# The skip bias of the second row pair, added by POOL in SBUF instead of by TensorE

**Trace summary.** How to read it: one execution, slowest core, us unless ns; L and a number is a source line. 1 busy time by engine, 2 the same in 40 slices (tenths; PEclk the granted TensorE clock), 3 DMA queues, 4 the chain that set the end, 5 groups by cost and what they waited for, 6 DMA issues and landing times.

```text
span 884.9 us, 17675 instructions
## 1 busy us (share of the span) xinstructions
PE 844.1 (95%) x6415; PEld 798.1 (90%) x6415; DVE 792.9 (90%) x1852; ACT 540.9 (61%) x1152; POOL 600.7 (68%) x508
## 2 busy tenths in 40 slices
PE   0899999999999999999999999999999999999993
PEld 0799999999999999999999999999999999999983
DVE  4688889999999899899999998999999989999982
ACT  1566766666666666666666666666666666666620
POOL 4655647777677677776777777767767777677455
PEclk9999999999999999999999999999999999999997
DMA  7345555566666666676666667676677666667554
GB/s 201 138 143 193 196 161 182 171 208 186 181 199 188 189 191 183 204 196 183 196 195 198 191 185 212 192 184 203 198 189 194 188 206 193 186 206 194 142 95 51
DMA packets 74323, 161.34 MB, mean 182 GB/s; under 512 B 14057, under 2 KB 39772, under 8 KB 74236
## 3 DMA queue, kind: packets, MB, share of 16 engines
q1 hardware_dynamic: 44186, 109.74, 38.8%
q0 software_dynamic: 28352, 48.89, 24.1%
q10 hardware_dynamic: 1698, 1.58, 0.6%
HBM read 98.29 MB, written 64.30 MB: 184 GB/s over the span
## 4 chain that ended last, share of the span: by engine, by line
PE 87%; DVE 4%; issue 2%; POOL 2%; DMA 1%; ACT 1%; ACTq 0%; DVEq 0%; SPq 0%; POOLq 0%
PE ps_y L1165 20%; PE ps_y L1170 10%; PE ps_kv L1180 9%; PE ps_hT L1153 9%; PE ps_y L1172 5%; PE ps_kv L1202 5%; PE ps_kv L1185 5%; PE ps_q L1180 5%; PE ps_sums L1211 5%; PE ps_hT_edge L1125 4%; PE ps_q L1185 3%; PE ps_kv L1205 2%; PE ps_e L1143 2%; PE ps_q L1190 1%; PE ps_kv L1194 1%
## 5 line engine op out<-in xcount | busy, mean ns | idle before, releaser
L520 POOL DMA_INDIRECT x_edge<-in_x,tile_rows x196 | 205.4, 1048 | 179.6 <-PE ps_e L1143 125.9
L647 ACT ACTIVATE normed<-x_in,shift,rstd 128x256 f32<-128x256 f32 x391 | 221.5, 591 | 0.0
L1165 PE MATMUL ps_y<-w_qs_high,hT_high 128*128 128x256 f32 (+1 forms) x782 | 218.5, 302 | 0.0
L1165 PE MATMUL ps_y<-w_qs_low,hT_high 128*128 128x256 f32 (+1 forms) x782 | 202.4, 281 | 0.0
L534 POOL DMA_INDIRECT out_rows<-final,tile_rows x98 | 160.3, 1636 | 34.3 <-issue 20.7
L868 DVE TENSOR_TENSOR hT_low<-ps_hT,hT_high 128x512 fp32r<-128x512 f32 x196 | 133.7, 682 | 31.8 <-ACT hT_high L667 30.8
L1170 PE MATMUL ps_y<-w_qs_high,hT_low 128*128 128x256 f32 (+1 forms) x782 | 155.6, 280 | 0.0
L512 POOL TENSOR_TENSOR rstd<-var_eps,minus_half 128x6 f32<-128x6 f32 x98 | 133.0, 1357 | 31.0 <-DVE var_eps L890 25.9
L1165 PEld LDWEIGHTS ps_y<-w_qs_high,hT_high 128*128 128x128 f32 (+1 forms) x782 | 147.8, 189 | 0.0
L1165 PEld LDWEIGHTS ps_y<-w_qs_low,hT_high 128*128 128x128 f32 (+1 forms) x782 | 147.7, 189 | 0.0
L905 DVE TENSOR_TENSOR x_in<-ps_y,x_in 128x512 f32<-128x512 f32 x196 | 133.1, 679 | 13.5 <-PE ps_y L1172 12.0
(11 more groups left out here) (160 smaller groups left out, 1786.1 us busy)
## 6 DMA issues: line engine op xcount, KB each, us to landing
x_in<-in_x SPq DMA_DIRECT2D x97, 512.0 KB, 6.1
out_rows<-x_in SPq DMA_DIRECT2D x97, 512.0 KB, 3.1
dst_row<-dst_table SPq DMA_DIRECT2D x98, 64.0 KB, 5.2
x_edge<-in_x,tile_rows POOLq DMA_INDIRECT x196
e_in<-in_edge_attr,tile_rows POOLq DMA_INDIRECT x98
out_rows<-final,tile_rows POOLq DMA_INDIRECT x98
final<-dst_table SPq DMA_DIRECT2D x7, 56.0 KB
x_in<-in_x SPq DMA_DIRECT2D x1, 336.0 KB, 5.8
```

The source lines that it names most:

```text
L520: pool.indirect_dma_start(out=to, out_offset=None, in_=table[:, :], in_offset=bass.IndirectOffsetOnAxis(ap=tile_rows[:, n, k:k + 1], axis= ...
L647: done = act.activation(normed[0:p, j, :], x_in[n % XR][0:p, j, :], ACT.Relu, scale=rstd[r][0:p, 2 + j:3 + j], bias=shift[r][0:p, 2 + j:3 ...
L1165: pe.matmul(at, hT[pair][:, k, c, 0:p], w_qs[part][:, c, D:2 * D], start=c == 0 and part == 0, stop=False)
```

**Timings so far.**

| what | before |
|---|---|
| time, median of 3 runs | 888.47 us (886.58 to 889.02) |
| the profiled execution: its time, its span | 886.92 us, 884.9 us |
| PE busy | 844.1 us (95%), 6415 instructions |
| DVE busy | 792.9 us (90%) |
| ACT busy | 540.9 us (61%) |
| POOL busy | 600.7 us (68%), 508 instructions |
| PE in the chain that ended last | 87% |

**Computes.**

```python
h = jnp.maximum(_layernorm(x, axis=-1), 0.0)
# inside the layer, on h:
q = (h @ Wq + bq).reshape(n, H, C)
k = (h @ Wk + bk).reshape(n, H, C)
v = (h @ Wv + bv).reshape(n, H, C)
...
alpha = jnp.sum(q[dst] * (k[src] + e), axis=-1) / jnp.sqrt(jnp.float32(C))
# softmax of alpha over the edges of one destination, then
out = jax.ops.segment_sum((v[src] + e) * alpha[:, :, None], dst, num_segments=n)
out = out.reshape(n, HC) + h @ Ws + bs
# result
x + out
```

**Change tried.** For the second pair (row tiles 2 and 3) TensorE's bias product is left out. `bs` is loaded once onto all partitions. POOL adds it to the two row tiles in `x_in`, after ACT has normalised them (it reads the same rows) and before DVE adds `ps_y`. POOL's new instruction for step n+1 stands in its step n, after `rstd_of` and ahead of the scatter.

```diff
+        bs_all = sb("bs_all", [P, D])
...
+            def add_skip_bias(n):
+
+                p, tiles = nodes(n == FULL)
+                pool.wait_ge(s_normed[1], n + 1)
+                rows = x_in[n % XR][0:p, 2:tiles, :]
+                pool.tensor_tensor(rows, rows, bs_all[0:p, :].unsqueeze(1).to_broadcast([p, tiles - 2, D]), ALU.add).then_inc(s_x_bs, 1)
+
...
                     gather(n + AHEAD)
                 if n + AHEAD - 1 < TILES:
                     rstd_of(n + AHEAD - 1)
+                if n == 0:
+                    pool.wait_ge(s_bs, 16)
+                    add_skip_bias(0)
+                if n + 1 < TILES:
+                    add_skip_bias(n + 1)
                 for m in weighed_in(n - 1):
...
+            act.dma_start(bs_all[:, :], bs[:].partition_broadcast(P)).then_inc(s_bs, 16)
...
                 dve.wait_ge(s_mm[pair], n + 1)
+                if pair:
+                    dve.wait_ge(s_x_bs, n + 1)
...
+                    in_x = pair == 1
                     for c in range(KC):
-                        pe.matmul(at, hT_low[pair][:, k, c, 0:p], w_qs[0][:, c, D:2 * D],
-                                  start=False, stop=False)
-                    done = pe.matmul(at, ones2[:, 0:p], bias2[:, 2 * D:3 * D], start=False, stop=True)
+                        done = pe.matmul(at, hT_low[pair][:, k, c, 0:p], w_qs[0][:, c, D:2 * D],
+                                         start=False, stop=in_x and c == KC - 1)
+                    if not in_x:
+                        done = pe.matmul(at, ones2[:, 0:p], bias2[:, 2 * D:3 * D], start=False, stop=True)
```

More of the change, by code:

```diff
@@ L316, in build @@
         s_y = sem2("y_pair_ready")
+        s_bs = sem("skip_bias_loaded")
+        s_x_bs = sem("x_with_skip_bias")
         s_k = sem("k_ready")
```

**Predicted.** TensorE was taken to bound the kernel before, a POOL-DVE-ACT loop the changed one. 12 steps at 9.8 us and 86 at 11.6 make 1116, less 6, against 816 now: about 295 us more, 1183 us, range 1130 to 1235.

**Outcome.** The kernel now needs 28.8% more time.

The changed kernel takes 1143.61 us, the median of 4 runs (1141.24 to 1143.77), against 887.88 us for the kernel before, run beside it. The ratio is 1.2877, 95% interval 1.2855 to 1.2899: slower by 256 us. The profiled execution spans 1142.0 us, against 884.9.

A forecast was written before the change was run, and what follows sets the result against it.

The forecast's parts named there:

- The loop binds in nearly every step: POOL waits for ACT's next step, ACT for DVE, DVE for POOL's rstd: once around per step, 11.6 us against 8.30.
- The turn is 11.6 us: Once around POOL, DVE and ACT: add 1.36, scatter 1.64, gathers 3.69, rstd 1.36, shift to ACT's fourth tile 2.76, hand-overs 0.8.
- hand-overs: Five passes from one engine to another within a turn, 0.1 to 0.3 us each, together 0.8 us.
- 86 steps take this turn: All steps after the first 12, at 11.6 us each, make 998 us; the 98 steps took about 816 before.
- the end gives back 6 us: In the last steps gathers fall away, which takes some 6 us off the 1116 us of all steps.
- The first 12 steps, without a scatter, take 9.8 us: The steps at the kernel's start have no scatter, so each was to take about 9.8 us.
- The removed products are worth 26 us: 195 bias products taken from TensorE, about 0.13 us each by its 844.1 us over 6415 instructions, some 26 us.
- the other side: POOL runs far enough ahead, the loop does not bind, the saved products bring 862 us; chance of faster 0.03.
- TensorE's clock may fall in its new gaps: TensorE waits inside the loop; if its clock falls in those gaps, the time goes above the forecast's sum.

**Why the prediction was right.**

Forecast: slower, 1183 us, 1130 to 1235. Measured: 1143.61 us, slower, inside the range, 39 us under the point.

**The main cause.** POOL's queue was given a wait for ACT's normalised rows of the next step, ahead of the scatter, the gathers and the rstd that ACT needs before it can begin the step after. That closes a loop through POOL, DVE and ACT with one turn per step. The shown numbers: with nothing but this wait put into the kernel before, it took 1079.59 us instead of 886.51; with the same add moved to POOL's next step, where its rows are ready, the changed kernel took 917.28 instead of 1143.61.

**The loop binds in nearly every step.** Right. DVE waited for rstd 96 times of 98 (276.4 us), POOL for the normalised rows 282.8 us.

**The turn is 11.6 us.** It was 11.33. Terms, forecast and measured: add 1.36 and 1.26; scatter 1.64 and 1.65; gathers 3.69 and 3.66; rstd 1.36 and 1.37; from the start of DVE's shift to the end of ACT's last row tile 2.76 and 2.75; hand-overs 0.8 and 0.63. Only the two terms without a row of their own were clearly off, the add and the hand-overs, and together they are the 0.27 us. The Trainium skill, "GPSIMD Engine Reference", section "Elementwise — side-by-side cycle accounting", gives 4497 ns for POOL's add of 2048 float32 values per partition; my estimate from that page, a quarter for 512 values, would be 1.12 us, and the trace's 1264 ns lies between that and my 1.36.

**86 steps take this turn, against 8.33 us each before (816 us over 98 steps), and the end gives back 6 us.** Several sizes were off here, all in the same direction. Full turns, with scatter, gathers and rstd, are 82 in the trace, not 86. They took 11.34 us in the mean, and the same 82 took 8.42 in the kernel before, so each grew by 2.92 us, 240 in all; by the forecast's figures they would have grown by 268. In the last steps the gathers fall away and then the rstd: the last turn took 6.87 us against 8.52, and what follows the last rstd 52.4 us against 51.8. Together that is 1 us less than before, where the forecast has 7 more (four steps at 3.3, less 6). These two stretches make 36 of the 39 us by which the forecast was too high.

**The first 12 steps, without a scatter, take 9.8 us.** Eleven of them took 9.4 (DVE's shift started at 88.36, 97.73 and 107.12 us) and one 11.1, and the first rstd came 2 us later than before. The whole stretch grew by 18.5 us, and the forecast had 18: right in sum, partly by luck.

**The removed products are worth 26 us, as 195 times 0.13.** This step failed in size. With them removed and no add, the kernel took 873.22 us against 886.51: 13.3 us, or 0.07 us each. The busy time of an engine divided by its instructions overstated here what one is worth. DVE at 90% was close behind, and may be what kept the rest; no run shows it. The miss did not move the forecast, since TensorE is not in the loop; but 862 us for the other side was out of reach, and 873 was the most that removing the products could give.

**TensorE's clock may fall in its new gaps.** It did: the mean granted clock went from 0.992 to 0.948 of its 2.4 GHz level, with TensorE busy 80% instead of 95%. But the time stayed below the sum and did not go above it: the turn of the loop passes TensorE by, and its measured terms leave no room for a slower clock.

**Missed altogether: POOL's add stretches DVE's instructions.** In the changed kernel this hides, as the add hardly ever runs beside the instructions concerned (shift 166 ns against 151, `expd` 0.28 us in all 14 places). With the add one step later it comes out: DVE's busy time rose by 54.5 us, the group of `expd`, one of the steps of the edge softmax, went from 284 to 1573 ns, and the kernel took 917.28 us, 44 us more than without any add. Not all of the 44 is this: where POOL had no wait in that kernel, its own queue, add included, made a step of 8.50 us, against 8.14 for the same steps without the add. Those steps make some 16 us of the 44, and the steps with a stretched instruction of DVE's edge softmax some 22. The Trainium skill, "SBUF — State Buffer", section "Who interferes with whom", says that a DVE instruction with two SBUF inputs contends with a POOL instruction that reads SBUF. The trace agrees beside the add: a 284 ns instruction took 2.09 us until POOL's add was over. Beside POOL's rstd, which also reads SBUF, DVE's `seg_max` with two SBUF inputs kept its 0.41 us; there the rstd took 1.54 us instead of 1.36.

**What to carry to other kernels.**

Before work is given to an engine with idle time, ask where in its queue it stands and what stands behind it. Add up the loop: from what the new instruction waits for, through all that the queue does next, back to what produces that same thing one step later; if it is longer than a step, it is the new step. Place the new instruction where its input is already there, and check that the queue with it still fits in a step, and that it doesn't run beside two-operand SBUF work of the neighbour that has no time to spare.

**What the runs showed of the hardware.**

- POOL's add of 128x512 float32 with both operands in SBUF took 1264 ns in the mean; DVE's add of the same shape, one operand in PSUM, 683 ns.
- With POOL's wait alone in the kernel, an indirect DMA on POOL's queue started 0.83 to 0.88 us after the end of the ACT instruction that it waited for. Behind a POOL add it started 0.18 us after the add.
- With the add one step later, DVE's instructions with two SBUF operands that ran into POOL's add were held up to its end: `expd` took 2.08 to 2.10 us in 10 of 14 places and 0.28 in the others. One with a single SBUF operand (`keep`, 0.20 us elsewhere) was held too, 1.31 and 2.03 us in two places. `seg_max`, two SBUF operands, kept 0.41 us beside POOL's rstd alone and took 2.31 us in the one place where it ran into the add.
- DVE's `hT_low`, one operand in PSUM, took 0.67 to 0.69 us beside POOL's add, and 682 ns in the mean without any add.
- In the changed kernel, right behind a gap of 1.13 us of TensorE, the granted clock was 0.56 of the 2.4 GHz level from 611 to 612 us, and products of 128x256 took 0.41 to 0.56 us instead of 0.28.
